# State space stage: VectorE's rotation of a new tile ahead of the normalisation of an older one

## The edit

In each step of VectorE's loop, the rotation of tile k is issued ahead of the normalisation of tile k-3 and no longer behind it. The operations and their number are the same, and the lists of the other engines are as they were.

```diff
                 for k in range(TILES + 3):
+                    if live(k, 0, TILES):
+                        hold(dve, g["v_projected"], k + 1)
+                        turn_phase(AB[:, (k % 2) * 512:(k % 2) * 512 + D], rowR[:, :], rowI[:, :], False, rot, k % 2)\
+                            .then_inc(g["rotated"].sem, 1)
+                        hold(dve, g["rotated"], k + 1)
                     if live(k, 3, TILES):
                         i = k - 3
                         hold(dve, g["rstd"], i + 1)
                         dve.tensor_scalar(tile(xn_all, i), tile(x, i), mv_pair[:, 2 * (i % 4):2 * (i % 4) + 1],
                                           rstd_pair[:, i % 4:i % 4 + 1], ALU.subtract, ALU.mult).then_inc(g["normed"].sem, 1)
-                    if live(k, 0, TILES):
-                        hold(dve, g["v_projected"], k + 1)
-                        turn_phase(AB[:, (k % 2) * 512:(k % 2) * 512 + D], rowR[:, :], rowI[:, :], False, rot, k % 2)\
-                            .then_inc(g["rotated"].sem, 1)
-                        hold(dve, g["rotated"], k + 1)
                     if live(k, 1, TILES):
                         i = k - 1
                         hold(dve, g["summed"], i + 1)
```

## The program it belongs to

```python
lambdas = _cayley_circulant_eigenvalues(a_params, n)
Bu = jnp.einsum('bsd,nd->bsn', u, B_w)
def step(h, bu_t):
    Wh = jnp.fft.ifft(lambdas * jnp.fft.fft(h.astype(jnp.float32))).real.astype(h.dtype)
    h_new = Wh + bu_t
    return (h_new, h_new)
_, hs = jax.lax.scan(step, h0, jnp.swapaxes(Bu, 0, 1))
y = jnp.einsum('sbn,dn->bsd', hs, C_w) + D * u
...
x = x + _L1_attn_ref(_layernorm(x, axis=-1), L1_attn_a_params, L1_attn_B_w, L1_attn_C_w, L1_attn_D)
x = x + _L1_ffn_ref(_layernorm(x, axis=-1), ...)   # begins with rms_norm and rope
```

## Where the time went without the edit

| what | value |
|---|---|
| median of 3 runs | 902.65 us |
| profiled execution, its own time | 900.25 us |
| its span | 898.4 us |
| PE, DVE, POOL, ACT busy | 88%, 59%, 52%, 48% of the span |
| chain that ended last | PE 60%, DVE 16%, ACT 10%, issue 6%, POOL 4%, DMA 4% |
| granted TensorE clock, mean | 0.984 |
| state space stage, first rotation to last normalisation | 502.52 to 551.15 us |

### Profiler output for the unedited kernel

The page is one execution under the profiler, slowest core; times in us unless marked ns, Lnnn a source line. Parts: engine busy times, 40 slices in busy tenths (PEclk is TensorE's granted clock), DMA queues, the critical chain, the costliest instruction groups (busy, mean ns, idle before and its releaser), DMA issues.

```text
span 898.4 us, 22545 instructions
## 1 busy us (share of the span) xinstructions
PE 788.5 (88%) x7777; PEld 583.2 (65%) x7777; DVE 533.3 (59%) x1449; ACT 427.7 (48%) x1495; POOL 465.1 (52%) x673
## 2 busy tenths in 40 slices
PE   5899987899979988899998777877789999999996
PEld 4777776788865436677776566766555666665654
DVE  4687877468764445678886575898452432432422
ACT  2777777166543432667576021778313333333322
POOL 5666665347657716987772278364756522121122
PEclk9999999999999999999999989999799999999999
DMA  6244434345554152765543700433285696165112
GB/s 219 55 114 117 143 116 119 100 139 163 162 142 117 47 161 82 199 179 153 145 140 90 281 1 23 121 95 95 81 302 160 179 285 172 24 177 165 19 14 23
DMA packets 67053, 115.00 MB, mean 128 GB/s; under 512 B 6528, under 2 KB 22656, under 8 KB 66944
## 3 DMA queue, kind: packets, MB, share of 16 engines
q1 hardware_dynamic: 60560, 106.29, 38.5%
q0 software_dynamic: 4080, 5.15, 3.5%
q10 hardware_dynamic: 2304, 2.13, 0.9%
HBM read 78.99 MB, written 34.55 MB: 126 GB/s over the span
## 4 chain that ended last, share of the span: by engine, by line
PE 60%; DVE 16%; ACT 10%; issue 6%; POOL 4%; DMA 4%; SPq 0%; POOLq 0%; DVEq 0%; another core or an unknown queue 0%; ACTq 0%
ACT probs L1346 6%; PE ps L1010 6%; PE ps L691 5%; PE ps L1171 5%; PE ps L1173 4%; PE ps L1172 4%; PE ps L707 4%; DVE probs L1876 3%; PE ps L731 2%; PE ps L1195 2%; PE ps L1183 2%; PE ps L589 2%; PE ps L1197 2%; PE ps L1196 2%; PE ps L591 2%
## 5 line engine op out<-in xcount | busy, mean ns | idle before, releaser
L1539 POOL TENSOR_TENSOR piece_out<-piece_in,piece_out 128x512 f16<-128x512 f32 x96 | 113.1, 1178 | 7.7
L1774 POOL DMA_INDIRECT out_x<-vbuf,kbuf x23 | 35.7, 1552 | 148.3 <-ACT vbuf L1463 127.4
L2349 DVE TENSOR_TENSOR probs<-ps,ctx_t 128x512 f32<-128x512 f32 x46 | 29.6, 686 | 126.8 <-PE ps L1173 120.9
L1538 POOL CAST piece_out<-piece_in 128x512 f16<-128x512 f32 x96 | 61.0, 636 | 45.1 <-DMA w_parts<-piece_out 44.4
L691 PE MATMUL ps<-pack_const,probs 128*128 128x128 f32 x512 | 74.4, 278 | 5.4 <-issue 3.1
L1171 PE MATMUL ps<-arena,qbuf 128*128 x184 | 70.1, 381 | 1.3 <-ACT qbuf L1456 0.8
L691 PEld LDWEIGHTS ps<-pack_const,probs 128*128 128x128 f32 x512 | 56.8, 141 | 21.9 <-issue 15.2
L569 PE MATMUL ps<-ones 128*128 128x256 f16 x455 | 61.5, 294 | 10.1 <-DMA pack_const<-in_const 9.5
L1172 PE MATMUL ps<-arena,qbuf 128*128 x184 | 69.8, 380 | 0.0
L1173 PE MATMUL ps<-arena,qbuf 128*128 x184 | 69.8, 379 | 0.0
L1287 ACT ACTIVATE probs<-probs,mx 128x256 f32<-128x256 f32 x128 | 63.1, 498 | 2.1 <-DVE mx L1876 2.1
(11 more groups left out here) (321 smaller groups left out, 2172.8 us busy)
## 6 DMA issues: line engine op xcount, KB each, us to landing
piece_in<-in_w SPq DMA_DIRECT2D x96, 256.0 KB, 3.0
w_parts<-piece_out SPq DMA_DIRECT2D x96, 256.0 KB, 3.3
arena<-w_parts SPq DMA_DIRECT2D x8, 3072.0 KB, 13.2
ctx_t<-in_ctx SPq DMA_DIRECT2D x32, 256.0 KB, 3.0
x_rows<-arena SPq DMA_DIRECT2D x1, 2990.0 KB, 12.1
qbuf<-x_rows ACTq DMA_DIRECT2D x16, 130.0 KB, 3.5
arena<-in_ffn SPq DMA_DIRECT2D x4, 517.0 KB, 4.6
mask_i<-in_mask SPq DMA_DIRECT2D x32, 64.0 KB, 2.9
```

Of the source, the lines that this page charges most:

```text
L1539: pool.tensor_tensor(both[:, PIECE:], src, both[:, 0:PIECE], ALU.subtract).then_inc(piece_split, 1)
```

## Measured

Change in run time: -0.43%.

With the change the kernel takes 898.46 us (median of 19 runs, 896.99 to 903.03), before it 902.93 us (median of 19 runs, 900.38 to 905.62). The ratio is 0.9957, with a 95% interval of 0.9945 to 0.9969. That is 3.9 us less, between 2.8 and 5.0 (the two medians lie 4.5 us apart). The profiled execution took 898.72 us, with a span of 896.9 us and a mean granted clock of 0.985.

What follows compares the result with a forecast made beforehand. The prediction took VectorE's 5.6 us steps, with a 0.93 us wait for GpSimd's root, as the bound. Filling it gains 2 x 0.93 + 3 x (0.93 - 0.57) = 2.9 us, less 0.4 us: 900.1 us, range 898.3 to 902.4 us.

Steps and rivals of the forecast that it cites:

- the chain of waits: VectorE's state space steps of 5.6 us: the chain runs through its 0.93 us idle gap before normalisation, awaiting GpSimd's inverse root.
- not all of 5 x 0.93 us comes back: Steps k = 3 to 7: of 4.7 us only 2.9 us return, since the rotation, now first, needs TensorE's projection.
- The size of the new wait: Last three rotations, with a rope transpose ahead: each waits about 0.57 us, from 3.16 us against 2.59 us of other work.
- the 5.6 us that the sum took for all: VectorE's steps k = 3 to 7: gains of 2 x 0.93 + 3 x (0.93 - 0.57) = 2.9 us.
- The 0.4 us taken off for a slow projection: TensorE's projection took 1.92 us instead of 1.03 in one step; if again, that step waits 1.4 us longer.
- a TensorE that is slow in four steps: From k = 4, steps take about 6.5 us and the kernel 905 us; slower by over 0.2% had chance 0.06.
- the stages behind start earlier by what is gained: Stages after the changed one: the net gain, 2.5 us, reaches them whole.

## Review

### Why the prediction was right about the gain, and where its terms were off

**The cause.** VectorE's steps of the state space stage had a hole of 0.93 us each (1.00 us in the first of the five), in which it waited for GpSimd's inverse root of the tile it had just measured. The prediction said that the chain of waits runs through this hole, and it did. The change puts a rotation into that hole in five steps (k = 3 to 7). They took 5.62, 5.62, 5.63, 5.64 and 5.92 us before and 4.55, 4.82, 5.21, 5.20 and 5.20 us after, 3.45 us less in sum; the next stage started 3.46 us earlier, and the kernel got faster by 3.9 us (2.8 to 5.0). With the rotation left in its old place and the wait removed by normalising with the older tile's root, which lay ready, the four steps behind the first shrank as well, to 5.07 to 5.21 us, and with the same changed numbers and the wait put back they took 5.63 to 5.92 us. So in the steps it is the filled wait that pays, and not an earlier rotation in itself.

**That not all of 5 x 0.93 us comes back: right.** The prediction said that the rotation, now first, would wait for a projection that hangs on the normalisation through ScalarE's square and scaled identity and TensorE's rope transpose and sum. The trace after shows this chain link by link for the first rotation that waits, and in the same order of time for the next two. With the normalisation moved one place further back the kernel took 908.44 us; with ScalarE's scaled identity issued ahead of its square on top of that, the stage fell from 52.87 to 45.19 us, as with the change (45.16). Two opposite edits thus show the loop. Part of the difference is TensorE's clock, which was 0.74 and 0.61 in two of the three slow steps; in the third, at 1.00 in both kernels, the step fell from 6.38 to 4.99 us.

**The size of the new wait: over-estimated.** The prediction took 0.57 us in each of the last three steps, from 3.16 us of loop and 2.59 us of VectorE's other work. With the change the loop took 2.98 us, and the other work took 2.82 us (519.35 to 522.17), because the last operation of the modulation now ran beside GpSimd's multiplication and took 0.55 us instead of 0.28. The idle time before the rotation was 0.19, 0.28 and 0.14 us in these steps. Most of this smaller wait is no gain: the loop sets the length of the step, and the slower work only fills more of it. The first two steps gave 1.87 us (1.86 forecast), the last three 1.58 us (1.08 forecast). Of the difference 0.3 us is the last step, which was longer before (5.92 us) than the 5.6 us that the sum took for all. The other 0.2 us is that the three steps took 5.20 to 5.21 us where the sum gives 5.27 us (5.63 - 0.36). The loop was shorter than the prediction took it: before the change the sum ahead of the projection waited for the rotation just issued, and afterwards that tile lay ready.

**The 0.4 us taken off for a slow projection: not needed in this trace, but real.** The granted clock was 1.00 in all five steps after the change (before it 0.75 to 1.00), and no projection took over 1.03 us. That is luck as far as the runs show. With the rotation ahead in the first two steps alone, a projection took 1.83 us, and the step with it 6.10 us instead of 5.63. With the normalisation moved further back, two projections of 1.91 us came with waits of 3.45 and 3.60 us. The prediction named a TensorE that is slow in four steps as the way to 905 us; with the normalisation moved further back it was slow in two, and the kernel took 908.44 us.

**That the stages behind start earlier by what is gained: right here, and not a law.** With the change, 3.46 us arrived in the next stage, as the last three steps kept their pace. When the wait alone was removed, in all steps but the first, the stage up to the last normalisation got 6.0 us shorter than with the wait and the same changed numbers, but the next stage began only 0.7 us earlier, and the kernels took 912.49 us without the wait and 911.93 us with it. GpSimd's rope rows then ended the stage, and TensorE's clock fell in the stage behind.

Together: 2.5 us were forecast net (900.1 us), 3.45 us came in the stage and 3.9 us (2.8 to 5.0) in the kernel, which at 898.46 us ended close to the low end of the range (898.3 us). The direction and the mechanism held; two terms were too careful, one by the size of the loop and one by the luck of the clock.

### What to carry to other kernels

Where an engine waits in every step for a short answer from another, put independent work of its own between question and answer. Then follow what was pushed back: the gain is bounded by the loop from the delayed operation to the work that now stands first, and an in-order list of a third engine (here a square ahead of a small copy) can be the link that closes it. Judge by when the next stage starts, not by the engine that got faster: with ScalarE's identity issued ahead of its square on top of the change, the stage was 0.56 us shorter and the next one began 1.04 us later, in one execution. And give an experiment that changes the numbers a control with the same numbers.

### What the runs showed of the hardware that I had not expected

- The same rotation operation between SBUF tiles (128x128, fp32, two SBUF inputs) took 0.28 to 0.59 us in one kernel, the long ones beside GpSimd's 128x128 operations (beside its 128x1 operations it stayed at 0.28 to 0.29 us); the one that reads PSUM stayed at 0.28 us throughout. With the normalisation behind the modulation, two steps had no such operation of GpSimd beside it, and there all took 0.28 to 0.29 us. The median of the second such operation (L2180) went from 285 ns before to 538 ns after the change, so part of the filled wait came back as slower work. The Trainium skill, "SBUF — State Buffer", section "Who interferes with whom", says that a VectorE instruction with two SBUF inputs contends with a GpSimd instruction that reads SBUF, and one with at most one SBUF input does not, unless it runs in a 2-port mode. Both traces agree for these operations.
- The granted clock is not fixed by the instructions. With TensorE idle for 2.60 us ahead of the same rope transpose, and the same instructions ahead of that, the transpose took 0.68 us with the full change (granted clock 1.00) and 1.18 us with the change in two steps alone (0.55). With the normalisation moved further back, it took 0.68 us even behind 3.08 us of idle time. Among the 19 runs of the changed kernel the slowest (903.03 us) had a mean clock of 0.980 and the fastest (896.99 us) 0.987. Most of the others lie in the same order, though not all (900.58 us at 0.987), so the clock goes with much of the spread.
- Other numbers through the same instructions made the expert stage 10.7 us longer (222.2 against 211.5 us). One matmul there waited 7.6 us for SyncE's signal that an expert's weights were loaded (0.5 us with the reference's numbers), and TensorE was busy 2.3 us longer (212.5 against 210.2 us) at a granted clock of 0.98 instead of 1.00. The experts are chosen from these numbers, which may order the blocks in another way; that was not tried.
